# Attention projections in parts, stacks by way of DRAM, and earlier expert transposes

### What is the reference?

```python
x = x + tanh(g_xattn[0]) * xattn(layernorm(x), ctx_768, Wq, bq, Wk, bk, Wv, bv, Wo, bo)
x = x + tanh(g_ffn[0]) * ffn(layernorm(x), router_w, w1, b1, w2, b2)

# xattn: q = query @ Wq + bq, k = kv @ Wk + bk, v = kv @ Wv + bv, split into 16 heads
attn = clip(einsum('bhqd,bhkd->bhqk', q, k) * scale, -CLAMP, CLAMP)
attn = softmax(attn)
x = einsum('bhqk,bhkd->bqhd', attn, v).reshape(B, Nq, Cq) @ Wo + bo

# ffn: each token goes to the expert of its largest router probability
h = gelu(einsum('ecd,edf->ecf', buf, w1) + b1[:, None, :])
eo = einsum('ecf,efd->ecd', h, w2) + b2[:, None, :]
y = eo[chosen_e, pos_c] * (chosen_p * kept)[:, None]
```

### What was edited?

Projections are issued in up to three parts, at the steps that the new plan names. The parts of q and k go to DRAM in one transfer each, and three transfers each read them back into the stacked operand. VectorE handles a fill one step later than TensorE; the layer norm of the next sequence is done at other steps. In the expert stage the transposes of the next expert's rows stand in the third down instead of the fourth.

```diff
@@ -102,7 +102,7 @@
     TILES = GROUPS * GT
     BT = CT * GT
     SLOTS, QUADS = 3, 3
-    STACK = 3 * HG * 16
+    STACK = 3 * 16
     TURN, WEIGH, NORM = 22, 5, 1
     FLOOR = -CLAMP + 64.0
     UP = 2.0 ** -10
@@ -110,18 +110,30 @@
     HALVES = ((0, 0), (0, 2), (1, 0), (1, 2))
     assert T == 4 and HG == 4 and CT == 4 and CKT == 3
 
-    PLAN = [(2, "q", 1, 0), (4, "k", 1, 0), (8, "v", 1, 0), (18, "q", 2, 0), (20, "k", 2, 0), (26, "v", 2, 0), (29, "v", 3, 0)]
-    PLAN += [(34, "q", 3, 0), (36, "k", 3, 0)] + [(38 + c, "x", c, 1) for c in range(CT)] + [(42 + c, "c", c, 1) for c in range(CKT)]
-    PLAN += [(50, "q", 0, 1), (52, "k", 0, 1), (60, "v", 0, 1)]
-    FILLS = [(-1, "x", c, 0) for c in range(CT)] + [(-1, "c", c, 0) for c in range(CKT)]
-    FILLS += [(-1, "q", 0, 0), (-1, "k", 0, 0), (-1, "v", 0, 0)]
-    later = [(b * BT + s, kind, n, b + ahead) for b in range(B) for s, kind, n, ahead in PLAN if b + ahead < B]
-    later += [(g * GT + GT + 1, "m", g, 0) for g in range(GROUPS)]
-    FILLS += sorted(later, key=lambda f: f[0])
+    PLAN = [((0, 1, 3), "q", 1, 0), ((4, 5, 7), "k", 1, 0), ((11, 13), "v", 1, 0)]
+    PLAN += [((16, 17, 19), "q", 2, 0), ((20, 21, 23), "k", 2, 0), ((24, 25, 27), "q", 3, 0), ((28, 29, 31), "k", 3, 0)]
+    PLAN += [((32, 33), "v", 2, 0), ((35, 36), "v", 3, 0)]
+    PLAN += [((s,), "x", c, 1) for c, s in enumerate((37, 39, 40, 41))] + [((s,), "c", c, 1) for c, s in enumerate((43, 44, 45))]
+    PLAN += [((47, 48, 49), "q", 0, 1), ((51, 52, 53), "k", 0, 1), ((60, 61), "v", 0, 1)]
+    HEAD = [("x", c) for c in range(CT)] + [("c", c) for c in range(CKT)] + [("q", 0), ("k", 0), ("v", 0)]
+    later = [(tuple(b * BT + s for s in steps), kind, n, b + ahead) for b in range(B) for steps, kind, n, ahead in PLAN if b + ahead < B]
+    later += [((g * GT + GT + 1,), "m", g, 0) for g in range(GROUPS)]
+    later.sort(key=lambda f: f[0][-1])
+    FILLS = [(-1, kind, n, 0) for kind, n in HEAD] + [(f[0][-1], *f[1:]) for f in later]
     place = {f[1:]: i for i, f in enumerate(FILLS)}
-    at_step = {}
+    at_step, parts_at = {}, {}
     for i, f in enumerate(FILLS):
         at_step.setdefault(f[0], []).append(i)
+        steps = later[i - len(HEAD)][0] if f[0] >= 0 else (-1,)
+        for k, s in enumerate(steps):
+            parts_at.setdefault(s, []).append((i, k, len(steps)))
+
+    write_at, read_at = {}, {}
+    for i, (s, kind, n, b) in enumerate(FILLS):
+        if kind in "qk":
+            g = b * CT + n
+            write_at.setdefault(s + 1 if s >= 0 else s, []).append(i)
+            read_at.setdefault(max(s + 4, (g - SLOTS + 1) * GT + TURN) if s >= 0 else s, []).append(i)
 
     def highs(i):
         return sum(1 for f in FILLS[:i + 1] if f[1] != "m")
@@ -193,6 +205,8 @@
         fill_high = sem("fill_high")
         fill_low = sem("fill_low")
         nan_sum = sem("nan_sum")
+        q_written = sem("q_written")
+        k_written = sem("k_written")
         q_stacked = [sem(f"q_stacked{i}") for i in range(SLOTS)]
         k_stacked = [sem(f"k_stacked{i}") for i in range(SLOTS)]
         score_full = sem("score_full")
@@ -215,6 +229,7 @@
         xr = x.rearrange("b (t p) c -> b p t c", p=P)
         cr = ctx_in.rearrange("b (t p) c -> b p t c", p=P)
         f32 = lambda t: t.bitcast(F32)
+        parts_dram = {kind: nc.dram_tensor(f"parts_{kind}", [2, P, S], F32).ap() for kind in "qk"}
         shift_dram = [nc.dram_tensor(f"shift_dram{i}", [GT, P], F32).ap() for i in range(2)]
 
         def v_part(n):
@@ -227,21 +242,25 @@
 
         @block.sync
         def _(sp):
+            def write_parts(i):
+                kind = FILLS[i][1]
+                high, low, written = (qh, ql, q_written) if kind == "q" else (kh, kl, k_written)
+                sp.wait_ge(fill_high, highs(i))
+                sp.dma_start(parts_dram[kind][0], f32(high[:])).then_inc(written, 16)
+                sp.wait_ge(fill_low, lows(i))
+                sp.dma_start(parts_dram[kind][1], f32(low[:])).then_inc(written, 16)
+
             def stack(i):
                 _, kind, n, b = FILLS[i]
                 g = b * CT + n
                 slot = g % SLOTS
-                high, low, stacked, done = (qh, ql, qs, q_stacked) if kind == "q" else (kh, kl, ks, k_stacked)
+                stacked, done, written = (qs, q_stacked, q_written) if kind == "q" else (ks, k_stacked, k_written)
                 if g >= SLOTS:
                     sp.wait_ge(turn_full, (g - SLOTS + 1) * GT)
-                sp.wait_ge(fill_high, highs(i))
-                for part in ((0, 1) if kind == "q" else (0, 2)):
-                    for j in range(HG):
-                        sp.dma_start(f32(stacked[slot][part * D:(part + 1) * D, j, :]), f32(high[j * D:(j + 1) * D, :])).then_inc(done[slot], 16)
-                sp.wait_ge(fill_low, lows(i))
-                part = 2 if kind == "q" else 1
-                for j in range(HG):
-                    sp.dma_start(f32(stacked[slot][part * D:(part + 1) * D, j, :]), f32(low[j * D:(j + 1) * D, :])).then_inc(done[slot], 16)
+                sp.wait_ge(written, 32 * (g + 1))
+                for k, part in enumerate((0, 0, 1) if kind == "q" else (0, 1, 0)):
+                    sp.dma_start(f32(stacked[slot][k * D:(k + 1) * D, :, :]),
+                                 parts_dram[kind][part].rearrange("(j p) s -> p j s", p=D)).then_inc(done[slot], 16)
 
             def lay_shift(g):
                 if g >= 2:
@@ -272,9 +291,10 @@
                         sp.dma_start(cx[:], cr[b + 1]).then_inc(ctx_in_s, 16)
                     if kind == "m":
                         lay_shift(n)
-                for i in at_step.get(s if s < 3 else s - 3, []) if s < 0 or s > 2 else []:
-                    if FILLS[i][1] in "qk":
-                        stack(i)
+                for i in write_at.get(s, []):
+                    write_parts(i)
+                for i in read_at.get(s, []):
+                    stack(i)
                 u = s - TURN - WEIGH - NORM - 1
                 if u >= 0 and u % GT == GT - 1:
                     g = u // GT
@@ -299,7 +319,7 @@
             pool.wait_ge(keep["made"], MADE)
             deviation(0)
             for s in range(LAST):
-                if s % BT == 28 and s // BT + 1 < B:
+                if s % BT == 16 and s // BT + 1 < B:
                     deviation(s // BT + 1)
                 u = s - TURN
                 if 0 <= u < TILES and u % HG == HG - 1:
@@ -307,10 +327,10 @@
 
         @block.tensor
         def _(pe):
-            def fill(i):
+            def fill(i, part, parts):
                 _, kind, n, b = FILLS[i]
                 bank = proj_bank[i % 2]
-                if i >= 2:
+                if part == 0 and i >= 2:
                     if FILLS[i - 2][1] == "v":
                         pe.wait_ge(fill_high, highs(i - 2))
                     else:
@@ -325,22 +345,23 @@
                         last = pe.transpose(bank[:, t * P:(t + 1) * P], src[:, t, n * P:(n + 1) * P], ident[:])
                 elif kind in "qk":
                     wh, wl, th, tl, tiles = (wqh, wql, xTh, xTl, CT) if kind == "q" else (wkh, wkl, cTh, cTl, CKT)
-                    if n == 0:
+                    if n == 0 and part == 0:
                         pe.wait_ge(fill_low, lows(place["x", CT - 1, b] if kind == "q" else place["c", CKT - 1, b]))
                     if n == 0 and b == 0:
                         pe.wait_ge(w_low, 2 if kind == "q" else 3)
-                    for k, (w, t) in enumerate(((wl, th), (wh, tl), (wh, th))):
+                    for k in range(part * 3 // parts, (part + 1) * 3 // parts):
+                        w, t = ((wl, th), (wh, tl), (wh, th))[k]
                         for c in range(tiles):
                             last = pe.matmul(bank[:], w[:, c, n * P:(n + 1) * P], t[:, c, :],
                                              start=(k == 0 and c == 0), stop=(k == 2 and c == tiles - 1))
                 elif kind == "v":
                     half, t0 = HALVES[n]
                     cols = slice(half * C // 2, (half + 1) * C // 2)
-                    if n == 0:
+                    if n == 0 and part == 0:
                         pe.wait_ge(fill_low, lows(place["c", CKT - 1, b]))
                     if n == 0 and b == 0:
                         pe.wait_ge(w_low, 4)
-                    for j in range(2):
+                    for j in range(part * 2 // parts, (part + 1) * 2 // parts):
                         keys = slice((t0 + j) * P, (t0 + j + 1) * P)
                         for k, (c_, w) in enumerate(((cTl, wvh), (cTh, wvl), (cTh, wvh))):
                             for c in range(CKT):
@@ -349,7 +370,8 @@
                 else:
                     pe.wait_ge(top_done, (n + 1) * GT)
                     last = pe.transpose(bank[0:GT, 0:P], top[n % 2][:], ident[:])
-                last.then_inc(fill_full, 1)
+                if part == parts - 1:
+                    last.then_inc(fill_full, 1)
 
```

(24 more changed lines are left out.)

### What does the profiler show before the change?

One profiled execution on the slowest core, in us unless ns is written; L12 is line 12 of the kernel. 1 busy time (PEld: TensorE's weight loads), 2 busy tenths in 40 slices (PEclk: granted clock), 3 DMA queues, 4 the chain that ended last, 5 costly groups with the idle time before them and its releaser, 6 DMA issues. The chain is left out here.

```text
span 2167.8 us, 27583 instructions
## 1 busy us (share of the span) xinstructions
PE 1897.9 (88%) x10318; PEld 1363.1 (63%) x10318; DVE 1224.3 (56%) x2040; ACT 739.2 (34%) x1395; POOL 478.8 (22%) x295
## 2 busy tenths in 40 slices
PE   3889989898989898986897489998999899989797
PEld 2545444444555444533654388888988898878786
DVE  3565757575656565555895444645464546464522
ACT  2243434344444333332221133333333333333320
POOL 1122222222222222234342120303030302030101
PEclk8899999999999998987999599999999999999899
DMA  5232323232322322214331463323223322323210
GB/s 170 59 103 69 93 64 92 63 102 69 82 82 67 92 66 61 69 40 180 121 117 60 88 225 126 130 83 126 83 98 113 112 96 89 126 90 118 75 36 29
DMA packets 132991, 203.97 MB, mean 94 GB/s; under 512 B 40263, under 2 KB 44871, under 8 KB 132816
## 3 DMA queue, kind: packets, MB, share of 16 engines
q1 hardware_dynamic: 122960, 172.44, 26.4%
q0 software_dynamic: 9888, 29.48, 4.0%
HBM read 126.02 MB, written 38.08 MB: 76 GB/s over the span
## 5 line engine op out<-in xcount | busy, mean ns | idle before, releaser
L525 DVE TENSOR_REDUCE top<-score_bank 128x1 f32<-128x512 f32 x512 | 337.7, 683 | 202.8 <-PE score_bank L361 201.8
L294 POOL TENSOR_SCALAR prob<-prob 128x2048 f32<-128x2048 f32 x128 | 242.6, 1896 | 723.3 <-ACT prob L461 723.3
L461 ACT ACTIVATE prob<-turn_bank 128x512 f32<-128x512 f32 x512 | 290.9, 596 | 282.5 <-PE turn_bank L372 278.2
L361 PE MATMUL score_bank<-ks,qs 96*128 96x512 f32 x512 | 244.7, 480 | 101.8 <-DVE top L525 56.1
L1316 ACT ACTIVATE gel<-up_bank,b1s 128x384 f32<-128x384 f32 x256 | 149.1, 582 | 410.9 <-PE up_bank L1210 389.3
L361 PEld LDWEIGHTS score_bank<-ks,qs 96*128 96x128 f32 x512 | 101.6, 199 | 251.2 <-DVE top L525 141.8
L1408 DVE CAST hh<-gel 128x768 fp32r<-128x768 f32 x128 | 71.9, 562 | 297.3 <-ACT gel L1316 296.2
L1210 PE MATMUL up_bank<-gTh,w1l 128*128 128x256 f32 (+1 forms) x1024 | 187.1, 305 | 51.0 <-issue 38.7
L372 PE MATMUL turn_bank<-qs,ks 97*128 97x512 f32 x512 | 214.3, 421 | 4.9 <-ACT prob L461 2.5
L1210 PEld LDWEIGHTS up_bank<-gTh,w1l 128*128 128x128 f32 x1024 | 158.1, 194 | 56.5 <-issue 41.2
L1166 POOL DMA_INDIRECT out<-res,idx_s x48 | 48.2, 1005 | 626.7 <-DVE res L1394 618.1
(11 more groups left out here) (197 smaller groups left out, 2642.9 us busy)
## 6 DMA issues: line engine op xcount, KB each, us to landing
w1s<-in_L_ffn_w SPq DMA_DIRECT2D x32, 1024.0 KB, 5.0
w2s<-in_L_ffn_w SPq DMA_DIRECT2D x32, 1024.0 KB, 5.2
qs<-qh SPq DMA_DIRECT2D x256, 64.0 KB, 2.0
ks<-kh SPq DMA_DIRECT2D x256, 64.0 KB, 2.0
xn<-in_x SPq DMA_DIRECT2D x8, 1024.0 KB, 6.1
qs<-ql SPq DMA_DIRECT2D x128, 64.0 KB, 2.0
ks<-kl SPq DMA_DIRECT2D x128, 64.0 KB, 2.0
attn_dram<-att SPq DMA_DIRECT2D x32, 256.0 KB, 2.3
```

Of the source, the lines that this page charges most:

```text
L294: pool.tensor_scalar(prob[n % QUADS][:], prob[n % QUADS][:], 1.0, EXP_FLOOR, ALU.min, ALU.max).then_inc(clipped, 1)
L361: pe.matmul(score_bank[s % 2][:], qs[g % SLOTS][0:R3, j, t * P:(t + 1) * P], ks[g % SLOTS][0:R3, j, :], start=True, stop=True).then_inc(sc ...
L461: act.activation(prob[n % QUADS][:, j, :], turn_bank[u % 2][:], ACT.Exp).then_inc(exp_done, 1)
L525: dve.tensor_reduce(top[g % 2][:, n:n + 1], score_bank[s % 2][:], AX_X, ALU.max).then_inc(top_done, 1)
```

### How long did it take before?

| what | before |
|---|---|
| time, median of 3 | 2170.56 us (2166.54 to 2172.81) |
| the profiled execution: its own time, its span | 2169.52 us, 2167.8 us |
| TensorE busy | 1897.9 us, 88% of the span |
| VectorE, ScalarE, GpSimd busy | 56%, 34%, 22% |
| granted TensorE clock, mean of the span | 0.933 |
| the same in the eight stretches of 100 us from 100 to 900 us | 0.95, 0.95, 0.93, 0.95, 0.93, 0.97, 0.93, 0.91 |
| TensorE busy in each of these | 87 to 92 us of 100 |

### Faster or slower?

The kernel now needs 5.4% less time.

| kernel | median us | lowest to highest | ratio to before, 95% interval |
|---|---|---|---|
| before | 2171.68 | 2166.54 to 2175.3 | 1 |
| after | 2053.47 | 2050.95 to 2058.44 | 0.946 (0.9433 to 0.9487) |

The account below looks back on a forecast made before the run. The prediction took TensorE to set the time in both stages, so only its gaps and clock could gain. Attention 24 + 25 + 20 - 10 = 59 us, experts 33 us: 92 us, giving 2078 us, range 2040 to 2125.

Parts of the forecast that it names:

- Stack holes: Attention, first score of a batch: six reads with earlier writes remove seven boundary holes left by 24 small transfers, 24 us.
- Row-maximum holes: Attention, score matmul: parts of v, q and k behind most normalising steps cover perhaps half of 49.9 us, 25 us.
- The clock and the short pauses: Attention: clock averaging 0.95 loses an estimated 43 us, of which half should return, 20 us.
- 39 us for idle time: Attention: 24 us from stack holes and 25 us from row-maximum holes, less 10 us back for the shift row.
- The forecast's list of holes: Attention: 2.85 us hole three steps after the normalising step; 3.51 us hole at a batch's first score.
- The shift row: Attention: VectorE takes turned maxima a step later, about 1.5 us more; 0.3 us in 32 groups, 10 us back.
- The slower case of the forecast: Attention: later shift row stalls every group by 4 us, new holes keep the clock low; 2185 us, chance of slower 0.03.
- The experts: Before the first up product: transposes in the third down let the fourth hide 33.3 us of TensorE idling, 33 us.
- the sum of 92 us: Whole kernel: net 59 us from the attention and 33 us from the experts, giving 2078 us.

### Why the forecast of 2078 us had the right sign and size, and where it failed

**The outcome and its main cause.** The change took the time from 2171.68 to 2053.47 us, 118 us less, and of the 115 us between the two traces 109 came from the attention. There two limits stood in series: TensorE waited for row maxima around VectorE's normalising chain, and it waited at group boundaries for 24 small stacking transfers, which the sync engine's queue took 15.9 us to issue; the ten transfers by way of DRAM took 4.0 us. Lifting the first limit alone does not pay: with only one v projection moved behind a normalising step, the kernel before went from 49.9 to 35.1 us of row-maximum waits but from 23.9 to 45.0 us of waits at group boundaries, and took 2185.49 us, 0.5% more than before. With the same move and the stacks through DRAM, it took 2108.15 us, 63 us less than before. Put back alone in the changed kernel, the old stacks gave 2093.29 us, about 37 us more once the 3 us by which the kernel before was longer alongside are taken off. Projections issued whole cost about 23 us there, taken in the same way. Together these two come to some 60 of the 109 us.

**Stack holes, forecast 24 us: right in kind.** The forecast read the 3.51 us hole at the first score of a sequence as the late stack, the last of whose transfers was issued 1.55 us before that score. The 23.9 us of such waits are gone after the change. That the stack would also have bound elsewhere, once the other holes closed, was not in the sum.

**Row-maximum holes, forecast as half of 49.9 us: right in kind, somewhat too large.** The waits fell to 18.3 us, but those for the context's low part rose from 1.6 to 16.1 us: the larger of the two holes in a sequence, 2.85 us, became one of 2.3 us at a context transpose. With 31.6 us saved and 14.5 us new, 17 us came back in this view, less than the 25 us forecast.

**The clock and the short pauses, forecast 20 us: the term of the attention that was mis-sized.** Half of an estimated 43 us was expected back. That took the clock of the stage as 0.95; its eight stretches of 100 us average 0.94, by which the loss is 51 us. In one sequence the granted clock rose from 0.94 to 0.99, so most of it returned: 5.3 us of 116.63 us per sequence by the two clocks, about 42 us over eight sequences, an estimate from these two rows. In the same sequence TensorE's idle time fell by 6.6 us and its busy time by 1.9 us more than the clock explains, an estimated 53 and 15 us over eight; the forecast had 39 us for idle time and nothing for such pauses. Splitting the projections is worth about 23 us by itself, since with each issued whole the changed kernel took 2079.72 us at nearly the same clock (0.98 over two sequences). The forecast's list of holes left that out. With the projections whole, the weight loads waited 28.0 us for row maxima over two sequences, against 13.6 us with the parts, while the matmul rows showed nearly nothing. The Trainium skill, page "Perfetto Trace Analysis", section "Identifying the Most-Contended Engine", says that the busy share of matmuls is no good measure of how near a kernel is to its limit, because they are pipelined, and names the weight loads' busy share as one of two better ones. These traces agree: with the projections whole two sequences took 214.60 us, with the parts 204.13 us, and the matmuls were busy for 95% of either, while the weight loads' share rose from 53% to 56%.

**The shift row, forecast 10 us of new stalls: little of it came.** The forecast had VectorE take the turned maxima a step later, and so the row's read 1.5 us later. Over the 32 groups the read was issued at a median of 4.33 us after the transpose, against 4.29 us before, and waits for this row from 100 to 950 us were 3.0 us against 0.5 us. VectorE's last operation on that path fell from a median of 1602 ns to 215 ns, about what the step costs. With VectorE at TensorE's step again the waits for this row were 3.2 us, so the later step did not add to them. The slower case of the forecast, 4 us in each of 32 groups, is 128 us, more than the 107 us that part its 2185 us from the forecast; it did not come.

**The experts, forecast 33 us: the step that failed.** The forecast took the holes ahead of an expert's first up product for the wait for the last turned tile, and had the earlier transposes hide them. The experts gained 6.9 us, and their waits ahead of up products that no engine explains fell from 40.1 to 31.8 us. At one hand-over of the changed kernel the last turned tile was ready 15.4 us before the next expert's first product, and a hole of 5.42 us stood there all the same. At the same hand-over before, the hole was 6.46 us and the tile ready 5.20 us before its end, so earlier transposes could win at most 1.26 us there. With the lengths of an expert's products fixed when the kernel is built, so that TensorE neither branches nor jumps over code, the waits put down to issue went from 31.8 us to none, and the time to 2017.8 us. The holes come with the branches. They also differ with the branch taken: in the changed kernel none or 2.16 us ahead of the length that stands first in the program, 9.71 us ahead of the one that stands last. That the time in them goes to fetching instructions is likely but only inferred: four packets of the instruction queue start in the 9.71 us hole and two in that of 5.42 us, and without the branches that queue moved 82 packets in place of 106. The Trainium skill, page "Runtime: NRT & Kernel Launch", section "Instruction fetch mechanics", says that a taken branch to code outside the fetched window has to bring it in by a transfer before it can go on. These runs agree with that as far as the packets and the vanished holes go. The forecast spread the waits as nearly 5 us over each of seven hand-overs; in the trace before, four of the seven hold nearly all of them, with 6.3 to 13.5 us each. It should have asked why holes put down to no engine should be one engine's tile, and why three hand-overs with the same transposes have almost none.

The two misses, 50 us too little in the attention and 26 us too much in the experts, cancel in part. So the sum of 92 us stood nearer to the 118 us than its terms did, which is luck and not the working.

**What stays open.** VectorE's later step is worth some 6 us by the medians, 2062.23 us without it, which the intervals don't separate from none. The new stacks alone in the kernel before, and the new places of the layer norm and of the other projections, were not run by themselves, so what each of these is worth is not shown.

### What carries over to other kernels?

When a queue or an engine off the critical path delivers just in time, closing a hole can open one there: look at the queue's total issue time per round (here 15.9 us of about 29) before pricing a hole, and change both together. A wait that the trace puts down to no engine, next to a data-dependent branch, is first to be tested by fixing the branch. Short waits behind pipelined matmuls are to be looked for in the weight loads.

### Not expected of the hardware

VectorE's 16x128 operation that rounds the shift row took a median of 1602 ns in the kernel before and 215 ns after. Before, 31 of the 32 such operations began during one of GpSimd's clips of 1.9 us and ended 0.07 to 0.08 us after it, as in this timeline of the kernel before; after, all but two of the 32 took 0.21 to 0.22 us:

```profile
248.37 1.89 POOL L294 TENSOR_SCALAR prob<-prob 128x2048 f32<-128x2048 f32 x1 [7.11 <-ACT prob L461]
248.68 1.66 DVE L504 TENSOR_SCALAR shift<-over 16x128 fp32r<-16x128 f32 x1
```

After, one such operation ran at 226.31 us for 0.21 us, clear of the clip of 223.82 to 225.72 us. The Trainium skill, page "SBUF — State Buffer", section "Who interferes with whom", has VectorE and GpSimd share a pair of ports under an exclusive lock; the 1.66 us that ended 0.08 us after the clip agree with that. A 128x4 product of VectorE with both inputs in SBUF went from a median of 1774 to 150 ns; at 343.57 us of the kernel before it ran 1.77 us and ended 0.02 us after a clip of 1.89 us that had begun at 343.43 us.
